# Attention block on one core: the weighted sum in two halves with a score between, odd maxima in halves, TensorE's bodies written out, the finished sum copied by ScalarE

## The chip, the cores and the metric

The kernel runs on one core of one Trainium2 chip. The metric is the device time of one execution in microseconds. TensorE (PE) multiplies matrices, VectorE (DVE), ScalarE (ACT) and GpSimd (POOL) work element by element, SyncE (SP) issues most DMAs. Each engine has a queue of its own and takes its instructions in order; engines wait for each other on semaphores. PEld is TensorE's weight load, which runs beside its matmuls.

## The reference

One transformer layer in fp32, post-norm, on x of 4 x 1024 x 256: attention with 16 heads of 16, rotary positions on half of each head, then a gated feed-forward block with int8 weights.

```python
q, k, v = (proj(wq), proj(wk), proj(wv))          # (b, 16, 1024, 16)
q, k = apply_rope(q, k, sin, cos)
att = softmax(einsum('bhqd,bhkd->bhqk', q, k) / sqrt(16), axis=-1)
y = einsum('bhqk,bhkd->bhqd', att, v)
x = layernorm(x + y.reshape(b, t, c) @ wo.T)
gate = silu((x @ w_gate) * s_gate);  up = (x @ w_up) * s_up
x = layernorm(x + ((gate * up) @ w_down) * s_down)
```

## The kernel before

Three phases follow each other. Phase 1 projects q, k and v for 8 chunks of 512 tokens, applies the rotation and stores q and k to DRAM in a high and a low part. Phase 2 is the attention. Phase 3 is the output projection, both norms and the feed-forward block, chunk by chunk.

Phase 2 takes the 64 pairs of batch and head in 16 groups of four heads (G = 4), two groups to a body, 8 bodies (BODIES). A body has 32 steps (STEPS): for each of its two groups and each of two chunks of 512 queries (QC), the eight key tiles of 128 keys (KT). Eight steps are called a chunk below. For one chunk the row maxima over all 1024 keys must be known before its scores, because the negative maximum is multiplied into the score as two extra rows of q. So in every step j two things run side by side on TensorE:

- Scores of the next key tile: four matmuls (`scores`, L527), one a head, 50 rows by 128 keys by 512 queries, each into one of three PSUM banks in turn (RING = 3). Score n waits for `exp_done` of the score three banks before it. ScalarE's `exps` (L824) turns each into `probs`, which has two sets of four; the four of a step wait for `pv_done` of the sum two key tiles earlier.
- Maxima for the chunk after: two rows r = 2j+26 and 2j+27, each two matmuls of 512 keys (`max_scores`, L482) into `mscore[r % 2]`, which is two banks. VectorE's `row_max` (L991) reduces all 1024 columns to one maximum and frees the two banks (`mscore_free`).

A score and a maximum are issued together by `beside(m)`, m = 0 to 3. SCORE_HEAD and MAX_HEAD give the heads such that the two use different halves of the array's rows (heads 0 and 1 lie in rows 0 to 63, heads 2 and 3 in rows 64 to 127). With n = 4(j+1)+m+1, the score of `beside(2)` is the fourth of key tile j+1, and that of `beside(3)` is the first of key tile j+2.

The weighted sum `times_v` (L613) of key tile j waits for all four of its exponentials. It is four matmuls, one a head, over 128 keys, each with 32 columns of weights (16 of v, 16 of ones for the row sums) and 512 queries, into four groups of 32 partitions of one bank, `pv`. In fp32 each call is two weight loads and two passes of the matmul, so a call of `times_v` is recorded as 8 and 8. After eight key tiles the sum is finished, VectorE's `copy_o` (L1077) copies `pv` to `o_sb` and counts `pv_free`; for that TensorE waits before the next chunk's first `times_v`, and SP's `store_o` waits for it too and issues five DMAs.

The order on TensorE in step j is `beside(0)`, `beside(1)`, `times_v`, `beside(2)`, `beside(3)`. In the fifth step of a chunk a transpose of the maxima (`transpose_max`, L491) stands behind `times_v`. On VectorE, the fourth step of a chunk has the two splits of the maxima behind the even row (`split_max_first` L1001, `split_max` L1005), the fifth `copy_rows` (L1013), the eighth `copy_o`, each between the even and the odd row. In the last body the steps 4, 5 and 6 have an inversion of row sums behind the odd row (`invert`, L1071). From its step 19 on there are no maxima left, and step 22 and 28 take matmuls of phase 3 in.

SP issues the loads of the next group's keys (`load_k`, L299, six DMAs) and queries (`load_q`, L308) when the scores that use the old ones are done. TensorE waits for them at the step whose row r begins a new chunk. The first seven bodies are a loop (`pe.Fori`), the last is written out; ScalarE, VectorE, GpSimd and SP have the same form.

Of the kernel before, what the change touches and what calls it, by code (L numbers as in the profile page):

```python
# [5 lines left out]
def build_attention_ffn_block(nc, x_nat, x_cols, w_qkv, w_out, rope_cos, rope_sin,  # L6
# [17 lines left out]
    P = 128  # L24
# [36 lines left out]
    SCORE_HEAD = (2, 0, 1, 3)  # L61
# [17 lines left out]
    with ctx:  # L79
# [37 lines left out]
        mx = sb("mx", [P, 2, MPC], fp32)  # L117
        mx_parts = sb("mx_parts", [P, P], fp32r)
# [98 lines left out]
        mscore_full = sem("mscore_full")  # L217
# [250 lines left out]
        def _(pe):  # L468
# [6 lines left out]
            def max_scores(i, r, half):  # L475
# [4 lines left out]
                if half == 0:  # L480
                    pe.wait_ge(mscore_free[r % 2], MPG * i + r // 2)
# [4 lines left out]
                if half == 1:  # L486
                    ins.then_inc(mscore_full, 1)
# [120 lines left out]
            def times_v(t, rt):  # L608

                p, kt = (rt // (QC * KT)) % 2, rt % KT  # L610
                pe.wait_ge(exp_done, G * (t + 1))
                for n, h in enumerate(SCORE_HEAD):
                    ins = nc.tensor.matmul(pv[2 * HD * h:2 * HD * (h + 1), :], v_ones[p][:, kt, h, :],  # L613
                                           probs[:, rt % 2, n, :], start=(kt == 0), stop=(kt == KT - 1),
                                           skip_group_check=True)
                ins.then_inc(pv_done, 1)

            first_scores(0)
            first_scores(1)
            max_scores(0, FIRST_MAX, 0)  # L620
            first_scores(2)
            max_scores(0, FIRST_MAX, 1)
# [3 lines left out]
            max_scores(0, FIRST_MAX + 1, 1)  # L626

# [19 lines left out]
            def phase2(i, last):  # L647
                for j in range(STEPS):
# [4 lines left out]
                    r = 2 * j + LEAD  # L653
                    ahead = not (last and r >= 2 * MPG)
                    if ahead and r % MPC == 0:
                        p, qc = (r // MPG) % 2, (r // MPC) % QC
                        if qc == 0:
                            pe.wait_ge(k_loaded[p], STACK_LOAD * (i + 1 + (r // MPG) // 2))
                        pe.wait_ge(q_loaded[p][qc], STACK_LOAD * (i + 1 + (r // MPG) // 2))

                    def beside(m):
# [4 lines left out]
                        if ahead:  # L666
                            max_scores(i, r + m // 2, m % 2)
# [8 lines left out]
                    times_v(t, j)  # L676
# [5 lines left out]
                    beside(2)  # L682
                    beside(3)
                    if last and j == ATTN0_STEP:

                        for k in range(2):
                            pe.wait_ge(mscore_free[k], GROUPS * MPG // 2)
# [5 lines left out]
            with pe.Fori(0, BODIES - 1) as i:  # L693
                phase2(i, False)
            phase2(BODIES - 1, True)
# [105 lines left out]
        def _(act):  # L801
# [74 lines left out]

            def phase2(i, last):
                for j in range(STEPS):
                    t = STEPS * i + j
                    if not (last and j == STEPS - 1):  # L880

                        act.wait_ge(pv_done, START + t)
                        exps(t + 1, j + 1)
                    if last and j == Y0_STEP:
                        y_high(0)
# [83 lines left out]
        def _(dve):  # L969
# [17 lines left out]
            def row_max(i, r):  # L987

                dve.wait_ge(mscore_full, 2 * MPG * i + r + 1)
                at = MAX_HEAD[r % G] * TPC + (r % MPC) // G  # L990
                nc.vector.tensor_reduce(out=mx[:, (r // MPC) % 2, at:at + 1], in_=mscore[r % 2],  # L991
                                        axis=AX.X, op=ALU.max).then_inc(mscore_free[r % 2], 1)
# [4 lines left out]
            def split_max_first(c, rc):  # L997

                for k in range(2):
                    dve.wait_ge(mscore_free[k], MPC // 2 * (c + 1))  # L1000
# [72 lines left out]
            def copy_o(i, k):  # L1073

                dve.wait_ge(pv_done, START + KT * (4 * i + k + 1))
                dve.wait_ge(o_stored[k % 2], START + O_STORE * (2 * i + k // 2))
                nc.vector.tensor_copy(o_sb[:, k % 2, :], pv).then_inc(pv_free, 1)  # L1077

            def phase2(i, last):
                for j in range(STEPS):  # L1080
                    more = not (last and j // KT == STEPS // KT - 1)
                    c = j // KT + 1
                    for r in (2 * j + LEAD, 2 * j + LEAD + 1):
                        if not (last and r >= 2 * MPG):
                            row_max(i, r)
                        if j % KT == KT - 1 and r % 2 == 0 and not (last and j == STEPS - 1):
                            copy_o(i, j // KT)

# [361 lines left out]
```

## Time and profile before

| | |
|---|---|
| Median of 3 runs | 1019.89 us (1019.18 to 1035.2) |
| The profiled execution | 1029.12 us |
| Its span, first to last instruction | 1027.3 us |
| Mean granted clock of TensorE, as a share | 0.986 |
| Busy: PE, PEld, DVE, ACT, POOL | 984.4, 528.1, 817.9, 677.7, 216.4 us |

Busy times are unions of an engine's instructions. A matmul's end is modelled, so TensorE's busy time holds waiting too: in a row of the timeline a start is measured, a length is not for PE. A row of the timeline may merge several instructions (x8). Where an idle time is shown in brackets, it is the engine's, with what released it. The chain of waits goes back from the last instruction, at each step to what released it.

### The profile page before, as it was taken

Reading aid. Unit: us, or ns where it says so; the run is one execution under the profiler, and the core shown is the slowest. Engines: PE = TensorE matmul, PEld = TensorE weight load, DVE = VectorE, ACT = ScalarE, POOL = GpSimd, SP = SyncE. Lnnn points to the kernel's source line nnn. Section 1 sums busy time; section 2 is a strip of 40 time slices with the busy share of each in tenths; the row PEclk is TensorE's granted clock in tenths of the full one; section 3 lists DMA queues with packets and bytes.
Section 4 is the critical chain, followed back from the end, with each engine's and each line's share of the span. In section 5 each row is a group of like instructions: output and inputs, shape, how many; then the busy total and the mean of one; then the engine's idle time right before and its main releaser. Section 6 shows DMA issues by size and latency. Waiting matters only on the chain.

```text
span 1027.3 us, 19887 instructions
## 1 busy us (share of the span) xinstructions
PE 984.4 (96%) x5895; PEld 528.1 (51%) x5895; DVE 817.9 (80%) x1023; ACT 677.7 (66%) x1273; POOL 216.4 (21%) x166
## 2 busy tenths in 40 slices
PE   8999999999999999999999999999999999999995
PEld 6877533333333333333333333333342688888884
DVE  4368899999999999999999999999942466666665
ACT  3332677777777777777777777777776445545542
POOL 4754400000000000000000000000001456666643
PEclk9999999999999999999999999999996899999999
DMA  7894213403133032230331304313202222222001
GB/s 268 235 315 172 84 30 51 69 21 53 40 55 52 22 53 48 43 55 22 52 56 38 52 22 67 52 27 61 76 7 67 70 65 83 82 82 75 28 21 42
DMA packets 47730, 72.16 MB, mean 70 GB/s; under 512 B 9808, under 2 KB 21712, under 8 KB 47696
## 3 DMA queue, kind: packets, MB, share of 16 engines
q1 hardware_dynamic: 43184, 67.15, 28.0%
q10 hardware_dynamic: 4512, 4.59, 1.3%
q8 instruction: 18, 0.29, 0.1%
q14 instruction: 16, 0.13, 0.0%
HBM read 45.49 MB, written 25.69 MB: 69 GB/s over the span
## 4 chain that ended last, share of the span: by engine, by line
PE 74%; ACT 13%; DVE 5%; issue 4%; DMA 2%; POOL 1%; SPq 0%; DVEq 0%; POOLq 0%; ACTq 0%
PE ps L613 25%; PE ps L527 24%; ACT probs L824 12%; PE ps L711 8%; PE ps L751 5%; PE ps L553 4%; PE ps L635 2%; PE ps L482 2%; PE ps L560 2%; DMA q_parts<-parts 1%; DVE mx L991 1%; PE ps L643 1%; DVE fused L1168 1%; PE ps L491 1%; DVE x L1127 1%
## 5 line engine op out<-in xcount | busy, mean ns | idle before, releaser
L991 DVE TENSOR_REDUCE mx<-ps 128x1 f32<-128x1024 f32 x512 | 602.3, 1217 | 43.0 <-PE ps L482 42.9
L824 ACT ACTIVATE probs<-ps 128x512 f32<-128x512 f32 x1024 | 529.2, 603 | 155.8 <-PE ps L527 155.8
L482 PE MATMUL ps<-k_stack,q_stack 48*128 48x512 f32 x1024 | 396.4, 467 | 2.2 <-DVE mx L991 2.1
L527 PE MATMUL ps<-q_stack,k_stack 50*128 50x512 f32 x1024 | 377.8, 450 | 19.9 <-ACT probs L824 3.5
L527 PEld LDWEIGHTS ps<-q_stack,k_stack 50*128 50x128 f32 x1024 | 168.9, 185 | 308.7 <-ACT probs L824 278.1
L613 PE MATMUL ps<-probs,v_ones 128*32 128x512 f32 x2048 | 277.1, 613 | 0.7 <-ACT probs L824 0.7
L482 PEld LDWEIGHTS ps<-k_stack,q_stack 48*128 48x128 f32 x1024 | 164.9, 184 | 31.5 <-DVE mx L991 14.1
L1264 POOL COPY v_ones<-v_all 128x512 f32 (+1 forms) x16 | 9.8, 614 | 572.1 <-PE ps L613 572.1
L1168 DVE SCALAR_TENSOR_TENSOR fused<-ps,su_sb,silu 128x512 f32<-128x512 f32 x64 | 47.3, 747 | 69.6 <-ACT silu L901 52.1
L1353 POOL TENSOR_TENSOR f_lo<-fused,f_hi 128x512 fp32r<-128x512 f32 x64 | 84.4, 1320 | 61.8 <-ACT f_hi L906 60.8
L906 ACT ACTIVATE f_hi<-fused 128x512 fp32r<-128x512 f32 x64 | 40.4, 631 | 67.1 <-DVE fused L1168 67.1
L613 PEld LDWEIGHTS ps<-probs,v_ones 128*32 128x32 f32 x2048 | 40.5, 108 | 64.8 <-ACT probs L824 47.6
L901 ACT ACTIVATE silu<-ps,sg_sb 128x512 f32<-128x512 f32 x64 | 43.4, 679 | 36.7 <-PE ps L711 31.9
L711 PE MATMUL ps<-x1t_hi,wg_sb 128*128 128x512 f32 x128 | 41.7, 408 | 0.0
L711 PE MATMUL ps<-x1t_hi,wu_sb 128*128 128x512 f32 x128 | 40.6, 399 | 0.0
L711 PE MATMUL ps<-x1t_lo,wu_sb 128*128 128x512 f32 x128 | 40.6, 399 | 0.0
L711 PE MATMUL ps<-x1t_lo,wg_sb 128*128 128x512 f32 x128 | 40.6, 398 | 0.0
L836 ACT ACTIVATE parts<-ps 128x512 fp32r<-128x512 f32 x16 | 9.6, 598 | 44.9 <-PE ps L553 36.3
L751 PE MATMUL ps<-wd_sb,f_lo 128*128 128x256 f32 x256 | 36.4, 280 | 1.0 <-POOL f_lo L1353 1.0
L751 PE MATMUL ps<-wd_sb,f_hi 128*128 128x256 f32 x256 | 36.9, 281 | 0.0
L751 PEld LDWEIGHTS ps<-wd_sb,f_hi 128*128 128x128 f32 x256 | 34.1, 188 | 1.9 <-issue 0.4
L751 PEld LDWEIGHTS ps<-wd_sb,f_lo 128*128 128x128 f32 x256 | 33.0, 188 | 1.2 <-issue 1.2
(96 smaller groups left out, 797.7 us busy)
## 6 DMA issues: line engine op xcount, KB each, us to landing
k_stack<-k_parts SPq DMA_DIRECT2D x96, 128.0 KB, 4.5
q_stack<-q_parts SPq DMA_DIRECT2D x192, 64.0 KB, 4.7
q_parts<-parts SPq DMA_DIRECT2D x16, 512.0 KB, 3.6
k_parts<-parts SPq DMA_DIRECT2D x16, 512.0 KB, 3.1
x_raw<-x_cols SPq DMA_DIRECT2D x8, 512.0 KB, 5.7
y_raw<-o_sb SPq DMA_DIRECT2D x128, 32.0 KB
y_in<-y_raw SPq DMA_DIRECT2D x16, 256.0 KB
r_in<-row_rinv SPq DMA_DIRECT2D x16, 256.0 KB
```

Source lines behind the costliest of these rows:

```text
L482: ins = nc.tensor.matmul(mscore[r % 2][:, half * NB:(half + 1) * NB], q_stack[p][at, qc, h, qt * P:(qt + 1) * P], k_stack[p][at, h, half * ...
L527: nc.tensor.matmul(score_bank(n), k_stack[p][at, h, kt * P:(kt + 1) * P], q_stack[p][at, qc, h, :], start=True, stop=True).then_inc(score_ ...
L553: ins = nc.tensor.matmul(p1_bank[b], w[:, k, cols], x[:, k, :], start=(m == 0), stop=(m == len(passes) - 1))
L613: ins = nc.tensor.matmul(pv[2 * HD * h:2 * HD * (h + 1), :], v_ones[p][:, kt, h, :], probs[:, rt % 2, n, :], start=(kt == 0), stop=(kt == ...
L711: ins = nc.tensor.matmul(acc, w[:, k, cols], x[:, k, :], start=(high and k == 0), stop=(not high and k == KC - 1))
L751: ins = nc.tensor.matmul(down_ps[:, t * C:(t + 1) * C], f[:, o, t * P:(t + 1) * P], wd_sb[:, o, :], start=(m == 0), stop=(m == 2 * OT - 1))
L824: nc.scalar.activation(probs[:, rt % 2, h, :], score_bank(G * rt + h), ACT.Exp, scale=SCALE)\
L901: nc.scalar.activation(silu[:, o % 2, :], g_ps[o % 2], ACT.Silu, scale=sg_sb[:, o:o + 1])\
L906: nc.scalar.activation(f_hi[s][:, o, :], fused[:, o % 2, :], ACT.Copy).then_inc(f_hi_done, 1)
L991: nc.vector.tensor_reduce(out=mx[:, (r // MPC) % 2, at:at + 1], in_=mscore[r % 2], axis=AX.X, op=ALU.max).then_inc(mscore_free[r % 2], 1)
L1168: nc.vector.scalar_tensor_tensor(out=fused[:, o % 2, :], in0=u_ps[o % 2], scalar=su_sb[:, o:o + 1], in1=silu[:, o % 2, :], op0=ALU.mult, o ...
L1353: nc.gpsimd.tensor_tensor(f_lo[s][:, o, :], fused[:, o % 2, :], f_hi[s][:, o, :].bitcast(fp32), ALU.subtract)\
```

## The change

Six edits. (1) `times_v` is called twice a step, `times_v(t, j, 0)` for the first 256 queries and `times_v(t, j, 1)` for the others, with `beside(2)` between and `beside(3)` behind the second. Only the first waits for the exponentials, only the second counts `pv_done`. (2) The maxima move by a quarter of a step: `beside(m)` now takes the halves in the order even second half, odd first, odd second, next even first. The wait for a new chunk's keys and queries moves with them from the step's start into `beside`. (3) An odd row is reduced in two halves of 512 columns into `mx_half`, each half with a semaphore count of its own, so that each bank is freed by itself; `split_max_first` first joins the halves of all eight odd rows by an elementwise maximum and waits for that. (4) SCORE_HEAD becomes (0, 1, 2, 3). (5) The eight bodies of TensorE are written out; the other engines keep their loops. (6) `copy_o` goes from VectorE to ScalarE, behind the exponentials of the eighth step of a chunk.

```diff
@@ -58,7 +58,7 @@
...
     MAX_HEAD = (2, 0, 3, 1)
-    SCORE_HEAD = (2, 0, 1, 3)
+    SCORE_HEAD = (0, 1, 2, 3)
     RING = 3
@@ -115,6 +115,7 @@
...
         mx = sb("mx", [P, 2, MPC], fp32)
+        mx_half = sb("mx_half", [P, 2, MPC // 2, 2], fp32)
         mx_parts = sb("mx_parts", [P, P], fp32r)
@@ -214,7 +215,7 @@
...
         v_ready = sem("v_ready")
-        mscore_full = sem("mscore_full")
+        mscore_full, mhalf_full, mx_joined = sem("mscore_full"), sem("mhalf_full"), sem("mx_joined")
         mscore_free = [sem(f"mscore_free{k}") for k in range(2)]
@@ -477,13 +478,17 @@
...
                 at, h = max_rows(r)
-                if half == 0:
-                    pe.wait_ge(mscore_free[r % 2], MPG * i + r // 2)
+                if r % 2 == 0 and half == 0:
+                    pe.wait_ge(mscore_free[0], MPG * i + r // 2)
+                if r % 2 == 1 and r > 1:
+                    pe.wait_ge(mscore_free[1], 2 * MPG * i + 2 * (r // 2) + half - 1)
                 ins = nc.tensor.matmul(mscore[r % 2][:, half * NB:(half + 1) * NB],
...
                                        start=True, stop=True)
-                if half == 1:
+                if r % 2 == 1:
+                    ins.then_inc(mhalf_full, 1)
+                elif half == 1:
                     ins.then_inc(mscore_full, 1)
@@ -605,25 +610,29 @@
...
-            def times_v(t, rt):
+            def times_v(t, rt, part):
                 p, kt = (rt // (QC * KT)) % 2, rt % KT
-                pe.wait_ge(exp_done, G * (t + 1))
+                cols = slice(part * CH // 2, (part + 1) * CH // 2)
+                if part == 0:
+                    pe.wait_ge(exp_done, G * (t + 1))
                 for n, h in enumerate(SCORE_HEAD):
-                    ins = nc.tensor.matmul(pv[2 * HD * h:2 * HD * (h + 1), :], v_ones[p][:, kt, h, :],
-                                           probs[:, rt % 2, n, :], start=(kt == 0), stop=(kt == KT - 1),
+                    ins = nc.tensor.matmul(pv[2 * HD * h:2 * HD * (h + 1), cols], v_ones[p][:, kt, h, :],
+                                           probs[:, rt % 2, n, cols], start=(kt == 0 and part == 0), stop=(kt == KT - 1),
                                            skip_group_check=True)
-                ins.then_inc(pv_done, 1)
+                if part == 1:
+                    ins.then_inc(pv_done, 1)
             first_scores(0)
+            max_scores(0, FIRST_MAX, 0)
             first_scores(1)
-            max_scores(0, FIRST_MAX, 0)
+            max_scores(0, FIRST_MAX, 1)
             first_scores(2)
-            max_scores(0, FIRST_MAX, 1)
             first_scores(3)
...
             max_scores(0, FIRST_MAX + 1, 1)
+            max_scores(0, FIRST_MAX + 2, 0)
@@ -650,21 +659,22 @@
...
                         pe.wait_ge(k_ones[1], 1)
-                    r = 2 * j + LEAD
-                    ahead = not (last and r >= 2 * MPG)
-                    if ahead and r % MPC == 0:
-                        p, qc = (r // MPG) % 2, (r // MPC) % QC
-                        if qc == 0:
-                            pe.wait_ge(k_loaded[p], STACK_LOAD * (i + 1 + (r // MPG) // 2))
-                        pe.wait_ge(q_loaded[p][qc], STACK_LOAD * (i + 1 + (r // MPG) // 2))
...
                             scores(i, n, last)
-                        if ahead:
-                            max_scores(i, r + m // 2, m % 2)
+
+                        r, half = divmod(2 * (2 * j + LEAD) + 1 + m, 2)
+                        if last and r >= 2 * MPG:
+                            return
+                        if r % MPC == 0 and half == 0:
+                            p, qc = (r // MPG) % 2, (r // MPC) % QC
+                            if qc == 0:
+                                pe.wait_ge(k_loaded[p], STACK_LOAD * (i + 1 + (r // MPG) // 2))
+                            pe.wait_ge(q_loaded[p][qc], STACK_LOAD * (i + 1 + (r // MPG) // 2))
+                        max_scores(i, r, half)
@@ -673,26 +683,26 @@
...
                         pe.wait_ge(pv_free, START + 4 * i + j // KT)
-                    times_v(t, j)
+                    times_v(t, j, 0)
                     if j % KT == 4 and not (last and j == STEPS - 4):
...
                     beside(2)
+                    times_v(t, j, 1)
                     beside(3)
...
                         for k in range(2):
-                            pe.wait_ge(mscore_free[k], GROUPS * MPG // 2)
+                            pe.wait_ge(mscore_free[k], (k + 1) * GROUPS * MPG // 2)
                         pe.wait_ge(wo_split, 2)
...
-            with pe.Fori(0, BODIES - 1) as i:
-                phase2(i, False)
-            phase2(BODIES - 1, True)
+            for i in range(BODIES):
+                phase2(i, i == BODIES - 1)
@@ -874,6 +884,12 @@
...
+            def copy_o(i, k):
+
+                act.wait_ge(pv_done, START + KT * (4 * i + k + 1))
+                act.wait_ge(o_stored[k % 2], START + O_STORE * (2 * i + k // 2))
+                nc.scalar.activation(o_sb[:, k % 2, :], pv, ACT.Copy).then_inc(pv_free, 1)
+
             def phase2(i, last):
@@ -881,6 +897,8 @@
...
                         exps(t + 1, j + 1)
+                        if j % KT == KT - 1:
+                            copy_o(i, j // KT)
                     if last and j == Y0_STEP:
@@ -986,10 +1004,17 @@
...
-                dve.wait_ge(mscore_full, 2 * MPG * i + r + 1)
                 at = MAX_HEAD[r % G] * TPC + (r % MPC) // G
-                nc.vector.tensor_reduce(out=mx[:, (r // MPC) % 2, at:at + 1], in_=mscore[r % 2],
-                                        axis=AX.X, op=ALU.max).then_inc(mscore_free[r % 2], 1)
+                if r % 2 == 0:
+                    dve.wait_ge(mscore_full, MPG * i + r // 2 + 1)
+                    nc.vector.tensor_reduce(out=mx[:, (r // MPC) % 2, at:at + 1], in_=mscore[0],
+                                            axis=AX.X, op=ALU.max).then_inc(mscore_free[0], 1)
+                else:
+                    for half in range(2):
+                        dve.wait_ge(mhalf_full, 2 * (MPG * i + r // 2) + half + 1)
+                        nc.vector.tensor_reduce(out=mx_half[:, (r // MPC) % 2, at, half:half + 1],
+                                                in_=mscore[1][:, half * NB:(half + 1) * NB],
+                                                axis=AX.X, op=ALU.max).then_inc(mscore_free[1], 1)
@@ -997,7 +1022,10 @@
...
                 for k in range(2):
-                    dve.wait_ge(mscore_free[k], MPC // 2 * (c + 1))
+                    dve.wait_ge(mscore_free[k], (k + 1) * MPC // 2 * (c + 1))
+                nc.vector.tensor_tensor(mx[:, rc % 2, 0:MPC // 2], mx_half[:, rc % 2, :, 0], mx_half[:, rc % 2, :, 1],
+                                        ALU.max).then_inc(mx_joined, 1)
+                dve.wait_ge(mx_joined, c + 1)
                 nc.vector.tensor_scalar(mx_part[0], mx_halves(rc), -1.0, None, ALU.mult).then_inc(mx_step, 1)
@@ -1070,12 +1098,6 @@
...
-            def copy_o(i, k):
-
-                dve.wait_ge(pv_done, START + KT * (4 * i + k + 1))
-                dve.wait_ge(o_stored[k % 2], START + O_STORE * (2 * i + k // 2))
-                nc.vector.tensor_copy(o_sb[:, k % 2, :], pv).then_inc(pv_free, 1)
-
             def phase2(i, last):
@@ -1083,9 +1105,6 @@
...
                             row_max(i, r)
-                        if j % KT == KT - 1 and r % 2 == 0 and not (last and j == STEPS - 1):
-                            copy_o(i, j // KT)
-
                         if j % KT == 3 and more and r % 2 == 0:
...
                             split_max(4 * i + c, c)
```

## Rows read from the trace of the kernel before

**Rows 1.** The page, part 4: shares of the chain that ended last, by engine.
```profile
PE 74%; ACT 13%; DVE 5%; issue 4%; DMA 2%; POOL 1%; SPq 0%; DVEq 0%; POOLq 0%; ACTq 0%
```

**Rows 2.** Windows: busy us of each engine (count), then granted clock, DMA share, GB/s.
```profile
780.00:800.00 20.00, 18.71 (x62) 5.60 (x62) 1.23 (x1) 9.32 (x18) 2.35 (x1) 0.51 0.11 31
```

**Rows 3.** Chain of waits around 400 us: start us, length us, what.
```profile
402.55 0.44 PE ps L527
...
403.02 0.60 ACT probs L824
...
403.67 0.50 PE ps L527
```

**Rows 4.** Timeline, all engines: start us, length us, engine, line, operation [idle before].
```profile
401.05 0.50 PE L527 MATMUL ps<-q_stack,k_stack 50*128 50x512 f32 x1
...
401.49 0.16 PEld L613 LDWEIGHTS ps<-probs,v_ones 128*32 128x32 f32 x8 [0.25 <-ACT probs L824]
...
402.49 0.50 PE L527 MATMUL ps<-q_stack,k_stack 50*128 50x512 f32 x1
...
402.82 0.39 PE L527 MATMUL ps<-q_stack,k_stack 50*128 50x512 f32 x1
...
403.02 2.06 ACT L824 ACTIVATE probs<-ps 128x512 f32<-128x512 f32 x4 [0.55 <-PE ps L527]
403.06 0.40 PE L527 MATMUL ps<-q_stack,k_stack 50*128 50x512 f32 x1
...
403.67 0.18 PEld L527 LDWEIGHTS ps<-q_stack,k_stack 50*128 50x128 f32 x1 [0.40 <-ACT probs L824]
```

**Rows 5.** Timeline of TensorE in the last body, without maxima: two weighted sums.
```profile
770.11 1.06 PE L613 MATMUL ps<-probs,v_ones 128*32 128x512 f32 x8
...
772.71 1.06 PE L613 MATMUL ps<-probs,v_ones 128*32 128x512 f32 x8
```

**Rows 6.** Timeline of TensorE in the last body, beside the inversions.
```profile
720.83 0.39 PE L482 MATMUL ps<-k_stack,q_stack 48*128 48x512 f32 x1
721.15 1.06 PE L613 MATMUL ps<-probs,v_ones 128*32 128x512 f32 x8
```

**Rows 7.** Timeline of TensorE at the lower clock: a weighted sum, the next pair.
```profile
784.73 1.93 PE L613 MATMUL ps<-probs,v_ones 128*32 128x512 f32 x8
786.59 1.22 PE L527 MATMUL ps<-q_stack,k_stack 50*128 50x512 f32 x2
```

**Rows 8.** Timeline of TensorE, one chunk earlier: first weighted sum after a transpose.
```profile
380.39 1.06 PE L613 MATMUL ps<-probs,v_ones 128*32 128x512 f32 x8
```

**Rows 9.** Timeline of VectorE: first split of the maxima, next maxima.
```profile
397.49 0.16 DVE L1001 TENSOR_SCALAR mx_parts<-mx 128x16 fp32r<-128x16 f32 x1
...
397.81 2.36 DVE L991 TENSOR_REDUCE mx<-ps 128x1 f32<-128x1024 f32 x2
```

**Rows 10.** Timeline of VectorE in the last body, without idle time.
```profile
719.27 2.29 DVE L991 TENSOR_REDUCE mx<-ps 128x1 f32<-128x1024 f32 x2
721.48 0.94 DVE L1071 RECIPROCAL sums_sb<-sums_sb 128x128 f32<-128x128 f32 x1
722.34 2.29 DVE L991 TENSOR_REDUCE mx<-ps 128x1 f32<-128x1024 f32 x2
...
726.48 0.68 DVE L1077 COPY o_sb<-ps 128x512 f32<-128x512 f32 x1
727.07 4.60 DVE L991 TENSOR_REDUCE mx<-ps 128x1 f32<-128x1024 f32 x4
```

**Rows 11.** ScalarE's copy after the last body: duration ns min/median/max, first and last start.
```profile
L894 ACT ACTIVATE o_sb<-ps x1: 597/597/597, 800.2 to 800.2; 128x512 f32<-128x512 f32 x1
```

**Rows 12.** Key loads: issue on SP's queue (timeline); the page's issues, KB, landing us.
```profile
405.62 2.69 SPq L299 DMA_DIRECT2D k_stack<-k_parts  x6
...
k_stack<-k_parts SPq DMA_DIRECT2D x96, 128.0 KB, 4.5
```

**Rows 13.** Weight loads of the weighted sum: duration ns min/median/max, first and last start.
```profile
L613 PEld LDWEIGHTS ps<-probs,v_ones x2048: 106/109/153, 113.8 to 798.2; 128*32 128x32 f32 x187
```

## What the change does to the time: a prediction

> **What bounds the kernel now.** I read the page first. Its chain is three quarters TensorE and 13% ScalarE [rows 1], although TensorE's busy share is 96%: matmul ends are modelled, so busy TensorE is not full TensorE, and a ScalarE share in the chain means that TensorE waits for ScalarE. The granted clock in windows came next: near 0.5 from 780 to 800 us [rows 2], the lower level of 1.2 GHz, where the attention has no maxima left and TensorE had worked with gaps before. Then came the chain of the stretch around 400 us, in order of time [rows 3]. It repeats one pattern every 2.6 us: a score (0.44), the exponential that reads it (0.60, and 0.05 to what it releases), a second score (0.50), and behind that the weighted sum (1.00 [rows 4]) and the next such score. Nearly all of the 256 steps have this pattern.
>
> The names come from the code. In step j the score of `beside(2)` is the fourth of its key tile. The scores have three banks, so `beside(1)` of the next step writes the bank that this score's exponential must first read, and `times_v` behind it needs the same exponential. `beside(2)` stands behind `times_v`. So there is a loop: `beside(2)`, fourth exponential, `beside(1)`, `times_v`, `beside(2)`. The timeline of TensorE shows the hole: after `beside(0)` at 403.06 the weight load of `beside(1)` waits until 403.67, 0.40 us of it put down to L824 [rows 4]. Two stretches exclude other causes. In the last steps, which have no maxima, a step still takes 2.60 us with VectorE nearly idle [rows 5]; there the body is already written out without a loop, so the loop itself costs no time that shows. And TensorE's own work from `beside(2)` to `beside(1)` is only 0.33+0.24+0.24.
>
> **What the change does to that loop.** `beside(2)` now stands after half of `times_v`. The loop becomes 0.44+0.60+0.05+0.44 plus half a weighted sum, with 0.57 for it (below) 2.1 us: no longer the slowest thing. Then TensorE's own sum decides, or VectorE's.
>
> **TensorE's step.** Let h be the time of one half of `times_v`, from its first weight load to that of the pair after it. The pairs keep their price: with SCORE_HEAD (0,1,2,3) and the maxima a quarter step later, each score still meets a maximum of the other 64 rows, so both run side by side as now. A pair right after a weighted sum takes 0.33 (402.49 to 402.82) and the next 0.24 (402.82 to 403.06) [rows 4]. A pair that has not waited takes 0.32 before a weighted sum (720.83 to 721.15, a step in which VectorE had held TensorE before) [rows 6]. `beside(2)`, now between two halves, has its weights exposed in front and a weighted sum behind, as the waiting `beside(1)` has now: 0.44 (401.05 to 401.49) [rows 4]. So the step is 0.33+0.24+0.32+0.44 = 1.33, plus 2h.
>
> h is not in the trace; the whole is 1.00 (401.49 to 402.49) [rows 4]. At half the clock it is 1.86 (784.73 to 786.59) [rows 7]. What doubles is then 0.86, and 0.14 is fixed. A half has half of the first and all of the second: h = 0.43+0.14 = 0.57. The bounds are 0.50 (half of all, nothing fixed) and 0.68 (0.57 plus one weight load of 0.11 [rows 13]); I take 0.57, because it comes from two rows of the same instruction. The step is 1.33+1.14 = 2.47.
>
> The Trainium skill, TensorEngine Tiling, Key Properties, speaks against the change: switching the tiling mode drains TensorE, and the halves switch between the tiling of the pairs and that of the weighted sum four times a step in place of two. By that rule the 0.14 is paid twice, and the trace agrees that it is there; without the rule h would be 0.50 and the forecast the 966 us of the second rival.
>
> **Eight steps.** One chunk of eight steps with its transpose takes 21.10 now (380.39 to 401.49) [rows 4, 8], eight plain ones 20.85, so the transpose costs 0.25; it stays. After: 8 x 2.47 + 0.25 = 20.01, plus what VectorE adds.
>
> **VectorE.** Two full reductions take 2.21 (719.27 to 721.48) where nothing waits, and four 4.60, so 1.10 to 1.15 each [rows 10]; I take 1.13. A reduction over 512 is not in the trace. Half of a full one is 0.55; a copy of 128x512 out of the same memory takes 0.68 by itself and 0.59 to its successor (726.48 to 727.07) [rows 10]. I take 0.60, nearest to that successor's start, and keep 0.55 and 0.68. Per step 1.13+1.20 = 2.33 instead of 2.26. Per chunk there are besides the two splits of the maxima (0.32 [rows 9]), the join (another such small operation with a wait on itself, 0.17), and the copy of the rows (taken at 0.25); the 0.59 of `copy_o` goes away. Eight steps: 18.64+0.74 = 19.4, under TensorE's 20.0. But the 0.49 of splits and join comes at once, between the even maximum and the odd halves of step 3; behind it on VectorE stand both halves, and TensorE's `beside(1)` waits for the first. From the order, a first half ends some 0.4 us before `beside(1)` wants its bank (even maximum ready 0.5 after `beside(0)`, as an exponential is after its score; 1.13+0.60+0.1 later is 2.3; wanted at 2.47+0.24 = 2.7), so about 0.1 us is lost. Eight steps after: 20.1.
>
> **ScalarE.** Four exponentials take 2.06 of the step [rows 4]; the copy of the finished sum is 0.60 [rows 11], once in eight steps. In order it stands behind the fourth exponential and in front of the next group's four, and waits for the second half of the sum. Counted from `beside(0)`, `beside(2)` starts at 0.24+0.32+0.57 = 1.13, its exponential 0.53 behind it (402.49 to 403.02 [rows 3, 4]), which ends near 2.3; the second half runs from 1.57 to 2.14. So the copy ends near 2.9, and TensorE asks for `pv_free` at its next weighted sum, at 2.47+0.24+0.32 = 3.03. I cost it at nothing; without that cover it costs up to 0.6 per chunk. SP's `store_o` waits for the same count and keeps its place; its DMAs have 16 steps.
>
> **Loads.** The wait for keys and queries is a quarter step earlier. The key loads go out from 405.62 and take 2.69 to issue, and the median landing is 4.5 [rows 12]: 412.8, wanted near 416 now and 2 us sooner then. Hidden.
>
> **The sum.** 21.10 - 20.1 = 1.0 a chunk, 32 chunks: 31 us. The three inversions in the last body (0.86 each on VectorE, 721.48 to 722.34 [rows 10]) hold TensorE in VectorE's pace in either kernel, 2.21+0.86 = 3.07 now and 2.33+0.86 = 3.19 then; that takes back about 0.8. Gain 30 us. The profiled execution took 1029.1 us (span 1027.3 and 1.8 around it), so 999 for one like it. The runs have a median of 1019.9, 9.2 lower; the attention steps are not likely to differ, the half clock from 780 on may. I take the gain off the median: **990 us**.
>
> **Rivals.**
> - *The second pass's weight loads are no longer covered* (slower). Each weighted sum is two passes, and the eight weight loads are over 0.16 after the first [rows 4], long before the first pass of a whole sum ends. With half a pass the cover is about 0.22, still enough by that row. If not, one load (0.11 [rows 13]) shows in each half: h = 0.68, step 2.69, chunk 21.9, 26 us more than before: 1046. From h = 0.63 on the change loses, from 0.67 by over 2%. Chance 0.09.
> - *No fixed part*: h = 0.50, TensorE 2.33, and VectorE's 19.4 decides: gain 1.7 x 32 = 54, 966 us. Against it stands the clock comparison. Chance 0.07.
> - *VectorE becomes the bound*: halves at 0.68 and full ones at 1.15 give 2.51 x 8 + 0.74 = 20.8, gain 9: 1011 us. For it: VectorE is already at 2.3 of 2.6. Chance 0.13.
> - *The copy is not covered*: it ends 0.15 us before it is wanted by my count; late by all of 0.6, a chunk is 20.7, gain 13: 1007 us. Chance 0.09.
> - That the loop through the fourth exponential stays is excluded by the order: half a sum has left it.
>
> **How the numbers follow.** The forecast has 0.62. Its own range is 980 to 1005: h of 0.55 to 0.60 moves 256 steps by -10 and +15 us. Within it 0.09 lies above the 2% line, 999.5 us; 2% is about what a measurement of this kernel can tell from no change. Faster by over 2%: 0.53+0.07 = 0.60. Within 2%: 0.09+0.13+0.09 = 0.31. Slower: 0.09. The range 975 to 1020 holds the forecast, the VectorE and the copy case, 0.84.
>
> **What would show it.** Right: the weighted sum in two groups of eight records some 0.57 long each, its first halves 2.47 apart; no ScalarE piece in the chain of most steps; the 0.40 before `beside(1)` gone; reductions over 512 near 0.6 apart; a short wait of the maxima's weights for VectorE once a chunk. Wrong: h above 0.63; VectorE without idle time and TensorE's maxima waiting for it every step; weighted sums waiting for ScalarE's copy; the clock falling before 750 us.

## The result, and the profile after

The changed kernel takes 990.51 us (median of 4 executions, 989.23 to 990.98), beside 1019.53 for the kernel before. The ratio is 0.9714 [0.9697, 0.9731]: faster by 29 us, 990 having been predicted. The profiled execution takes 990.98 us with a span of 989.2. Between the two profiled executions lie 38 us, 9 more than between the medians: that of before has the stretch at half the clock [rows 2] and a mean clock of 0.986, while its executions of 1018 to 1020 us have 0.995 to 0.998. Ratios here leave out executions whose clock was disturbed, except that of e2, where three of the four were; medians are over all of a kernel.

The page of the changed kernel: the chain by engine, the instruction queue (packets, MB, share), and the two kinds of reductions (busy us, mean ns | idle before).

```profile
q8 instruction: 58, 0.95, 0.4%
...
PE 91%; DVE 4%; issue 2%; ACT 2%; DMA 1%; POOL 0%; DVEq 0%; POOLq 0%; ACTq 0%
...
L1015 DVE TENSOR_REDUCE mx_half<-ps 128x1 f32<-128x512 f32 x512 | 327.2, 680 | 0.2 <-PE ps L485 0.2
...
L1010 DVE TENSOR_REDUCE mx<-ps 128x1 f32<-128x1024 f32 x256 | 312.9, 1222 | 10.6 <-PE ps L485 2.7
```

ScalarE's share of the chain was 13% [rows 1] and is 2%: in most steps TensorE no longer waits for exponentials. VectorE's two reductions of an odd row are 680 ns each as records, but overlap at their ends, as the next view shows.

The timeline of the changed kernel around 400 us, all engines (start us, length us, engine, line, operation, in brackets the idle time before):

```profile
386.49 0.64 PE L620 MATMUL ps<-probs,v_ones 128*32 128x256 f32 x8
...
395.84 0.60 ACT L891 ACTIVATE o_sb<-ps 128x512 f32<-128x512 f32 x1
...
396.60 0.64 PE L620 MATMUL ps<-probs,v_ones 128*32 128x256 f32 x8
...
401.54 0.64 PE L620 MATMUL ps<-probs,v_ones 128*32 128x256 f32 x8
402.10 0.49 PE L532 MATMUL ps<-q_stack,k_stack 50*128 50x512 f32 x1
...
402.54 0.64 PE L620 MATMUL ps<-probs,v_ones 128*32 128x256 f32 x8
403.10 0.50 PE L532 MATMUL ps<-q_stack,k_stack 50*128 50x512 f32 x1
...
403.44 0.39 PE L532 MATMUL ps<-q_stack,k_stack 50*128 50x512 f32 x1
...
403.68 0.40 PE L532 MATMUL ps<-q_stack,k_stack 50*128 50x512 f32 x1
...
403.90 1.23 DVE L1010 TENSOR_REDUCE mx<-ps 128x1 f32<-128x1024 f32 x1
404.00 0.64 PE L620 MATMUL ps<-probs,v_ones 128*32 128x256 f32 x8
...
405.04 0.16 DVE L1026 TENSOR_TENSOR mx<-mx_half 128x8 f32<-128x8 f32 x1
405.24 0.18 DVE L1029 TENSOR_SCALAR mx_parts<-mx 128x16 fp32r<-128x16 f32 x1
...
405.45 0.18 DVE L1033 SCALAR_TENSOR_TENSOR mx_parts<-mx,mx_parts 128x16 fp32r<-128x16 f32 x1
405.55 1.29 DVE L1015 TENSOR_REDUCE mx_half<-ps 128x1 f32<-128x512 f32 x2
...
406.30 0.18 PEld L485 LDWEIGHTS ps<-k_stack,q_stack 48*128 48x128 f32 x1 [0.20 <-DVE mx_half L1015]
...
406.72 0.64 PE L620 MATMUL ps<-probs,v_ones 128*32 128x256 f32 x8
```

One step is the distance of two first halves, 401.54 to 404.00: 2.46, in the order first half 0.56, pair 0.44, second half 0.56, three pairs 0.34, 0.24 and 0.32. The two odd halves from 405.55 take 1.29 together, less the 0.68 of one record: their starts are 0.6 apart. The wait before `beside(1)` (0.40, [rows 4]) is gone. One chunk is 386.49 to 406.72: 20.23, in place of 21.10 [rows 4, 8]. 0.87 times 32 chunks is 28 of the 29 us. ScalarE's copy of the sum ends at 396.44, and the weighted sum that needs it starts at 396.60, as far behind the one before it (2.47) as in any other step.

Another 0.25 is still lost once a chunk: in the fourth step VectorE does join and splits (405.04 to 405.55), so the first odd half starts late, and the weights of `beside(1)` wait for its bank until 406.30. Waits of the changed kernel (us in total, times, longest us):

```profile
PEld ps L485 <- DVE mx_half L1015: 6.6, 31, 0.5
```

31 times, once a chunk but for the last.

The windows of the changed kernel (busy us and count of each engine, then granted clock, DMA share, GB/s): the clock holds up to the feed-forward part, where before had 0.51 [rows 2].

```profile
755.00:780.00 25.00, 24.05 (x153) 16.44 (x153) 9.08 (x20) 15.94 (x27) 11.37 (x8) 1.00 0.30 84
780.00:803.00 23.00, 21.44 (x140) 19.38 (x140) 12.61 (x25) 9.85 (x16) 15.06 (x11) 1.00 0.21 62
```

### The profile page after: what moved, and what is told of

Read it like the earlier page. It is cut to its first block, busy times and chain, and to the rows that moved or that the text cites. A ratio compares the mean times of both kernels' runs of the same rounds, so it can differ in the third digit from the quotient of the medians.

```text
span 989.2 us, 23172 instructions
## 1 busy us (share of the span) xinstructions
PE 967.0 (98%) x7943; PEld 532.4 (54%) x7943; DVE 823.6 (83%) x1280; ACT 696.7 (70%) x1304; POOL 216.7 (22%) x166
## 4 chain that ended last, share of the span: by engine, by line
PE 91%; DVE 4%; issue 2%; ACT 2%; DMA 1%; POOL 0%; DVEq 0%; POOLq 0%; ACTq 0%
PE ps L620 28%; PE ps L532 28%; PE ps L721 9%; PE ps L485 7%; PE ps L558 6%; PE ps L761 5%; PE ps L565 2%; PE ps L644 2%; PE ps L652 1%; PE ps L496 1%; DVE x L1146 1%; DVE fused L1187 1%; PE ps L575 1%; ACT probs L834 1%; ACT silu L919 1%
## 5 line engine op out<-in xcount | busy, mean ns | idle before, releaser
L532 PE MATMUL ps<-q_stack,k_stack 50*128 50x512 f32 x1024 | 373.5, 445 | 1.3 <-ACT probs L834 1.3
L485 PE MATMUL ps<-k_stack,q_stack 48*128 48x512 f32 x1024 | 371.8, 447 | 0.3
L1015 DVE TENSOR_REDUCE mx_half<-ps 128x1 f32<-128x512 f32 x512 | 327.2, 680 | 0.2 <-PE ps L485 0.2
L620 PE MATMUL ps<-probs,v_ones 128*32 128x256 f32 x4096 | 327.0, 391 | 0.5 <-ACT probs L834 0.4
L1010 DVE TENSOR_REDUCE mx<-ps 128x1 f32<-128x1024 f32 x256 | 312.9, 1222 | 10.6 <-PE ps L485 2.7
L620 PEld LDWEIGHTS ps<-probs,v_ones 128*32 128x32 f32 x4096 | 80.7, 108 | 151.2 <-issue 137.5
```

The lines of the kernel that those rows point to most:

```text
L485: ins = nc.tensor.matmul(mscore[r % 2][:, half * NB:(half + 1) * NB], q_stack[p][at, qc, h, qt * P:(qt + 1) * P], k_stack[p][at, h, half * ...
L532: nc.tensor.matmul(score_bank(n), k_stack[p][at, h, kt * P:(kt + 1) * P], q_stack[p][at, qc, h, :], start=True, stop=True).then_inc(score_ ...
L620: ins = nc.tensor.matmul(pv[2 * HD * h:2 * HD * (h + 1), cols], v_ones[p][:, kt, h, :], probs[:, rt % 2, n, cols], start=(kt == 0 and part ...
L1015: nc.vector.tensor_reduce(out=mx_half[:, (r // MPC) % 2, at, half:half + 1], in_=mscore[1][:, half * NB:(half + 1) * NB], axis=AX.X, op=AL ...
```

## The experiments

The theory: the 30 us come from the loop of waits through the fourth exponential, which the halves of the sum open; the other edits only keep what would otherwise be lost. Rival theories: another edit brings the gain by itself (odd halves, written-out bodies, the copy), or the price of a half is not 0.57 with a fixed part. Ratios are to the kernel before, with the 95% interval.

### The sum undivided in the changed kernel: e1_whole_sum

```diff
-                cols = slice(part * CH // 2, (part + 1) * CH // 2)
+                cols = slice(0, CH)
...
                     beside(2)
-                    times_v(t, j, 1)
                     beside(3)
...
```

> The changed kernel with the weighted sum undivided behind the second pair of a step; quarter shift, halved odd maxima, written-out bodies and ScalarE's copy stay. Theory (the loop of fourth exponential, next score, whole sum, next fourth score sets the pace): the step is back at 2.60, a chunk at about 21.1, 1019 us (1014 to 1022). Rival (VectorE's earlier release of banks or the copy's move brought the gain, and TensorE has no hole of its own): stays within 5 us of 990.

Measured: 1.0012 [0.9972, 1.0053], 1023.55 us, 1.5 above the range expected. All other edits together bring nothing. The chain of waits of this kernel in order of time (start us, length us, what):

```profile
395.15 0.44 PE ps L532
...
395.62 0.61 ACT probs L832
...
396.26 0.49 PE ps L532
...
396.77 1.00 PE ps L620 x8
397.76 0.44 PE ps L532
```

That is the pattern of before [rows 3], 397.76 - 395.15 = 2.61: the loop is back with the whole sum. Of the other edits, the quarter step of the maxima and the order of heads were not undone one by one.

### The halves alone, in the loop: e2_halves_alone

```diff
...
-                    times_v(t, j)
+                    times_v(t, j, 0)
...
                     beside(2)
+                    times_v(t, j, 1)
                     beside(3)
```

> The kernel before with the weighted sum in halves around the third pair, and nothing else: maxima not shifted, odd rows whole, VectorE copies, TensorE in a loop. Theory: the odd row is complete only with the fourth pair, now behind the second half, at 2.13+0.56 = 2.7 after the first pair; its reduction of 1.13 frees both banks at 3.9, and the next third pair wants them at 1.13+2.47 = 3.6. TensorE waits for VectorE in every step, 2.78 a step, a chunk near 22.5, about 1064 us, slower than before. Rival (the halves alone carry the gain, VectorE follows): 990 to 1000.

Measured: 1.164 [1.149, 1.179], a median of 1190.5 us and 1141.9 in the profiled execution, more than expected by 126 and 78 us. The step is 2.85, and at each of the six ends of TensorE's loop at which it turns back there is an interval of about 8.2 us between two weighted sums, with a lower clock for 10 to 27 us after. I had not seen the loop as a price; the runs below take the two apart.

### The loop put back into the changed kernel: e5_loop

```diff
-            for i in range(BODIES):
-                phase2(i, i == BODIES - 1)
+            with pe.Fori(0, BODIES - 1) as i:
+                phase2(i, False)
+            phase2(BODIES - 1, True)
```

> The changed kernel with TensorE's first seven bodies in a loop again, so that its waits go through registers. Theory: the register instructions run beside the matmuls as in the kernel before and only the seven loop ends can show, at a microsecond each at most: 990 to 997. Rival (with the hole in the step gone there is nothing to hide them, some 6 instructions of 0.03 us a step): 0.1 to 0.2 a step, 1013 to 1035 us.

Measured: 1.046 [1.037, 1.055], 1082.39 us. Both expectations were wrong. Within a body the step is 2.467 as without the loop, so addresses in registers cost nothing; the loss is at the six loop ends at which the seven turns go back. TensorE's timeline of this kernel at one of them:

```profile
200.08 0.79 PE L532 MATMUL ps<-q_stack,k_stack 50*128 50x512 f32 x1 [5.80 <-issue]
```

Its windows there; its instruction queue on the page, and from 190 to 201 us (packets, MB, share):

```profile
190.00:200.00 10.00, 4.28 (x44) 1.52 (x36) 4.48 (x6) 4.65 (x9) 0.62 (x1) 0.84 0.82 120
...
200.00:207.00 7.00, 6.92 (x38) 2.52 (x38) 4.25 (x5) 3.26 (x6) 0.00 (x0) 0.50 0.11 21
```

```profile
q8 instruction: 76, 1.25, 0.5%
...
q8 instruction: 2, 0.03, 1.5%
```

TensorE stands still for 5.80 us and waits for nothing that the views show; the interval between the two sums is 7.5 to 8.0 at the six ends, where 1.47 is due. The granted clock is 0.50 behind it, the level of 1.2 GHz, for 10 to 27 us. The profiled execution (1067.25 us) takes 76 us more than that of the changed kernel, and the two ratios lie as far apart (the medians 92): 13 an end, 6.4 of hole and about as much at the lower clock.

The views leave branches out, but the trace has their records, and these name what TensorE stands for: its branch at the end of this loop (L704) takes 5.94 to 6.44 us each of the six times that it turns back, and 0.08 at the last, when it goes on. In before the same branch (L693) takes 0.22 to 0.24. The instruction queue moves 76 packets, where the changed kernel moves 58 for eight bodies written out and before 18 with its loop, none of them from 200 to 700 us. 76 is 18 more than every body once: the longer body is fetched anew on each turn, and three packets more at each of the six ends. A packet has 16 KB (0.95 MB for 58). Six bodies more make 24 packets more when before is written out (42, e8), so its body has four packets, which stay held; the changed body has six, which do not.

The Trainium skill, Runtime: NRT & Kernel Launch, Instruction fetch mechanics, says that prefetch goes straight on, and that a taken branch whose target lies outside the window of two pages forces a fetch of that page before execution goes on; the trace agrees on the fetch, with two packets moved in this hole. It differs on the window: four packets of 16 KB stay held in before, and here the measurement decides. That page's advice to write code out is right for this body and worth nothing for that of before (next run). The hole lies where SP has just issued the next loads and the DMA share is 0.82; whether that makes it longer was not tried.

### The kernel before, written out: e8_before_written_out

```diff
-            with pe.Fori(0, BODIES - 1) as i:
-                phase2(i, False)
-            phase2(BODIES - 1, True)
+            for i in range(BODIES):
+                phase2(i, i == BODIES - 1)
```

> The kernel before with TensorE's bodies written out and nothing else. Theory (at the loop ends of the kernel before no step is longer than another, so the loop costs it nothing): 1017 to 1021. Rival (the loop costs each kernel what it cost the changed one with its loop, some 6 us at each of seven ends): about 975 to 980.

Measured: 1.0013 [0.9975, 1.0052], 1019.99 us. Before's loop costs nothing that can be seen. Its body has 32 matmuls and weight loads a step, with the halves 48.

### The kernel before with two bodies a turn: e10_two_bodies

```diff
-            with pe.Fori(0, BODIES - 1) as i:
-                phase2(i, False)
+            with pe.Fori(0, (BODIES - 2) // 2) as i:
+                phase2(2 * i, False)
+                phase2(2 * i + 1, False)
+            phase2(BODIES - 2, False)
             phase2(BODIES - 1, True)
```

> The kernel before, weighted sum whole, but TensorE's loop takes two bodies at a turn (three turns, then two bodies written out). Theory (a loop whose body has grown too long for what TensorE keeps of its instructions must fetch them anew at the loop's end): a hole of about 6 us at each of the loop's two ends, more blocks of instructions fetched than the 18 of before, 1030 to 1050 us. Rival (the holes come with the halves or with waits on registers that have no slack, not with the length of the body): no hole, 1017 to 1021.

Measured: 1.016 [1.011, 1.021], 1035.98 us. No halves are in it, and its two loop ends have the hole: intervals of 7.32 and 7.02 instead of 2.61, with the lower clock for 13.7 us behind each. Timeline of TensorE, and its waits:

```profile
284.73 0.79 PE L527 MATMUL ps<-q_stack,k_stack 50*128 50x512 f32 x1 [4.33 <-issue]
```

```profile
PE ps L527 <- issue: 8.4, 2, 4.3
```

The branch takes 5.20 and 4.92 us, and the queue moves 51 packets, before 18. So the length of the body makes the hole, and nothing in the halves.

### The halves alone, written out: e9_halves_written

The edit of e2 with that of e8.

> The kernel before with the weighted sum in halves and TensorE's bodies written out, maxima, odd rows and copy as before. Theory (without the loop ends what remains is TensorE waiting for VectorE's whole odd rows, 1.47+1.38 = 2.85 a step in the profile of the halves alone): a chunk near 23, 1075 to 1090 us. Rival (the loop ends and the lower clock behind them were all of the loss): 990 to 1000.

Measured: 1.053 [1.047, 1.059], 1083.04 us. Three of its five executions take 1073 to 1083, 1077 on average; the profiled one of e2 takes 65 us more, which is the price of its loop ends. The timeline of this kernel shows why the halves alone lose:

```profile
502.83 0.18 PEld L482 LDWEIGHTS ps<-k_stack,q_stack 48*128 48x128 f32 x1 [0.38 <-DVE mx L994]
...
504.39 2.35 DVE L994 TENSOR_REDUCE mx<-ps 128x1 f32<-128x1024 f32 x2 [0.49 <-PE ps L482]
...
505.67 0.18 PEld L482 LDWEIGHTS ps<-k_stack,q_stack 48*128 48x128 f32 x1 [0.19 <-DVE mx L994]
```

Now TensorE waits for VectorE and VectorE for TensorE in most steps, here for 0.38 and 0.19 and for 0.49: the row's two banks come free only together, and the step is 2.85. So the halves alone lose, and the rest without them (e1, 1.0012) brings nothing: the gain needs both.

### Odd rows whole in the changed kernel: e3_odd_whole

```diff
-                    for half in range(2):
-                        dve.wait_ge(mhalf_full, 2 * (MPG * i + r // 2) + half + 1)
-                        nc.vector.tensor_reduce(out=mx_half[:, (r // MPC) % 2, at, half:half + 1],
-                                                in_=mscore[1][:, half * NB:(half + 1) * NB],
...
+                    dve.wait_ge(mhalf_full, MPG * i + r // 2 + 1)
+                    nc.vector.tensor_reduce(out=mx[:, (r // MPC) % 2, at:at + 1], in_=mscore[1],
...
```

> The changed kernel, but odd rows are reduced whole, over 1024 columns, and both banks freed at once. Theory: the odd row is complete at 1.69 after the first pair, reduced at 2.85, the banks seen free at 2.9, and the next second pair wants its first bank at 2.71; it waits, its weights then show (0.44 in place of 0.32), and the step goes round a loop of 0.56+1.13+0.09+0.44+0.57 = 2.79: a chunk near 22.6, about 1066 us. Rival (VectorE's shorter time, 2.26 in place of 2.33, lets it keep up): 985 to 992.

Measured: 1.0567 [1.0471, 1.0662], 1081.06 us, 15 above what was expected, most of it because the step is 2.84 and not 2.79. The same wait in the timeline, 505.67 - 502.83 = 2.84:

```profile
502.40 0.18 PEld L485 LDWEIGHTS ps<-k_stack,q_stack 48*128 48x128 f32 x1 [0.32 <-DVE mx L1014]
...
502.83 0.64 PE L620 MATMUL ps<-probs,v_ones 128*32 128x256 f32 x8
...
503.96 1.23 DVE L1014 TENSOR_REDUCE mx<-ps 128x1 f32<-128x1024 f32 x1 [0.39 <-PE ps L485]
...
505.67 0.64 PE L620 MATMUL ps<-probs,v_ones 128*32 128x256 f32 x8
```

VectorE has less to do here (one reduction in place of two, no join) and the kernel is 90 us slower: the odd halves are worth their earlier release, not time on VectorE.

### The copy of the sum on VectorE: e4_copy_vector

```diff
-                        if j % KT == KT - 1:
-                            copy_o(i, j // KT)
...
+                        if j % KT == KT - 1 and r % 2 == 0 and not (last and j == STEPS - 1):
+                            copy_o(i, j // KT)
```

The first lines are ScalarE's, the others VectorE's.

> The changed kernel with the copy of the finished sum back on VectorE, where it was: between the even and the odd row of a chunk's eighth step. Theory: the sum now ends with its second half, 2.2 after the first pair, while the even row is reduced at 1.63, so VectorE waits and then copies 0.6; the odd halves start at 2.85, the first bank is free at 3.5, wanted at 2.71: 0.8 lost a chunk, 26 us, about 1016. Rival (VectorE has the room, the copy is covered there too): 990 to 993.

Measured: 1.0025 [0.9987, 1.0063], 1025.78 us, 10 more than expected. Timeline, all engines, and the waits between 150 and 700 us:

```profile
417.88 0.69 DVE L1097 COPY o_sb<-ps 128x512 f32<-128x512 f32 x1 [0.58 <-PE ps L620]
...
418.49 1.28 DVE L1007 TENSOR_REDUCE mx_half<-ps 128x1 f32<-128x512 f32 x2
...
419.23 0.18 PEld L485 LDWEIGHTS ps<-k_stack,q_stack 48*128 48x128 f32 x1 [0.95 <-DVE mx_half L1007]
```

```profile
PEld ps L485 <- DVE mx_half L1007: 31.4, 52, 1.1
```

The copy now waits 0.58 for the second half of the sum and runs 0.69, with the odd halves queued behind it. The interval to the next chunk's first half grows from 1.47 to 2.47 and 2.59: 1.0 to 1.1 in 31 chunks is some 33 us, the whole gain. I had expected 0.8. The wait and the copy come as I had counted them; but from the start of the first odd half (418.49) to the load of the weights that wait for its bank (419.23) it is 0.74 and not 0.65, and a pair that has waited takes 0.42 and not 0.32.

### Quarters: e7_quarters

```diff
-                cols = slice(part * CH // 2, (part + 1) * CH // 2)
+                cols = slice(part * CH // 4, (part + 1) * CH // 4)
```

with one quarter behind each of the four pairs; those lines are left out here.

> The changed kernel with the weighted sum in four quarters of 128 queries, one behind each pair. Theory (each group of the sum between pairs has a fixed 0.14, and each pair between two groups takes 0.44): a quarter is 0.21+0.14 = 0.36, the step 4 x (0.44+0.36) = 3.2, 0.72 more than with halves: 256 steps, about 1170 us. Rival (the fixed part belongs to the whole sum, or is hidden when TensorE never waits): below 1050.

Measured: 1.158 [1.150, 1.167], 1182.54 us. TensorE's timeline of this kernel:

```profile
501.55 0.43 PE L620 MATMUL ps<-probs,v_ones 128*32 128x128 f32 x8
501.90 0.50 PE L532 MATMUL ps<-q_stack,k_stack 50*128 50x512 f32 x1
502.34 0.43 PE L620 MATMUL ps<-probs,v_ones 128*32 128x128 f32 x8
502.69 0.50 PE L532 MATMUL ps<-q_stack,k_stack 50*128 50x512 f32 x1
```

A quarter takes 0.35 and its pair 0.44; four times 0.785 is 3.14, and the step is 3.15. By the fixed part of the prediction a quarter is 0.215+0.14 = 0.355. The line through whole, half and quarter is thus the one that the two clocks gave.

### The join and the splits spread: e6_splits_spread

```diff
+                        if j % KT == 2 and more and r % 2 == 1:
+                            join_max(4 * i + c, c)
                         if j % KT == 3 and more and r % 2 == 0:
                             split_max_first(4 * i + c, c)
+                        if j % KT == 3 and more and r % 2 == 1:
                             split_max(4 * i + c, c)
```

> The changed kernel with the three small operations on the maxima spread over VectorE's order: the join behind the odd row of the chunk's third step, the first split behind the even row of the fourth, the second split behind its odd row. Theory (the 0.25 us that a chunk loses in its fourth step is this burst, which makes TensorE wait for the first odd half): the loss goes, 0.25 x 31 = 8 us, 982 to 984, and no pair waits for VectorE. Rival (the loss comes from the transpose and the copy of the rows, or VectorE is at its bound in any order): 989 to 992.

Measured: 0.9629 [0.9575, 0.9683], 984.74 us, 6 us better than the changed kernel by the medians and 9 by the ratios. Timeline of VectorE, and the waits:

```profile
407.61 0.17 DVE L1026 TENSOR_TENSOR mx<-mx_half 128x8 f32<-128x8 f32 x1
...
408.85 0.17 DVE L1031 TENSOR_SCALAR mx_parts<-mx 128x16 fp32r<-128x16 f32 x1
...
410.12 0.16 DVE L1035 SCALAR_TENSOR_TENSOR mx_parts<-mx,mx_parts 128x16 fp32r<-128x16 f32 x1
```

```profile
PEld ps L485 <- DVE mx_half L1015: 0.9, 3, 0.4
```

The three small operations are 1.25 apart, a reduction behind each, and the wait is 0.9 us in all instead of 6.6. By the starts of its sums a chunk is 19.98 to 20.00, where it was 20.23: the stall of 0.25 a chunk (31 of them 8 us) was theirs.

### A narrower transpose on top: e11_narrow_turn

```diff
-                nc.tensor.transpose(dst[:, 0:P], mx_parts[:, :].bitcast(fp32), ident_f[:, :])\
+                nc.tensor.matmul(dst[0:PARTS * MPC, 0:P], mx_parts[:, 0:PARTS * MPC], ident_r[:, :],
...
```

> The changed kernel with the splits of the maxima spread over VectorE's order, and the transpose of the maxima made as a product of their 32 columns with an identity matrix in the one-pass type, in the same tiling of the array as the weighted sum that stands before it, in place of a full 128x128 transpose. Theory (the 0.26 that the transpose takes a chunk are mostly the changes of tiling): 0.15 less a chunk, 5 us under the spread kernel, 977 to 980. Rival (the 0.26 is the transpose itself): 981 to 985.

The edit of e6 is in it too. Measured: 0.9651 [0.9608, 0.9693], 982.58 us, not told apart from e6. TensorE's timeline: one turn still takes 0.20, where it was 0.26.

```profile
402.17 0.25 PE L497 MATMUL ps<-ident_r,mx_parts 128*32 128x128 f32 x1
402.37 0.49 PE L534 MATMUL ps<-q_stack,k_stack 50*128 50x512 f32 x1
```

I had expected 0.15 a chunk and it is 0.06, about 2 us in all: too little to be seen. What the rest of the 0.20 consists of stays open. e6 and e11 are the fastest versions of this case.

## Why the prediction was right, point by point

- **The bound.** Right: the loop through the fourth exponential was what a step waited for. e1 has all the rest and 2.61 again.
- **TensorE's step.** Right, 2.47 as predicted and measured, and term by term: 0.34, 0.24, 0.32 and 0.44 for the pairs, 0.56 to 0.57 for a half. The fixed part of 0.14, from two rows at the two levels of the clock, holds down to a quarter (e7). It belongs to the change between sum and pairs, not to the half: in the last step of the changed kernel, where both halves stand behind each other, the timeline of TensorE shows

```profile
762.75 1.07 PE L620 MATMUL ps<-probs,v_ones 128*32 128x256 f32 x16 [0.40 <-ACT probs L834]
```

  and the next phase's matmul 1.00 later, the price of a whole sum. That agrees with the rule on switching that the prediction named from the Trainium skill, TensorEngine Tiling, Key Properties, and the 0.56 excludes the rivals of no fixed part (0.50) and of uncovered weight loads of the second pass (0.68). Whether the 0.14 is the drain of that rule is not shown: the first weight load of a sum (0.11 [rows 13]), which nothing covers behind another operation, would fit as well, and no run parts the two.
- **The chunk.** Here a term was mis-sized: "so about 0.1 us is lost" to join and splits. Measured is 0.25. The first odd half ends about 0.16 late, and a pair that has waited then shows the load of its weights, about 0.10, which the prediction used elsewhere (0.44 for a pair that has waited) and left out here. The chunk is 20.23 instead of 20.1, 4 us in all; e6 removes the whole 0.25.
- **VectorE.** Two halves start 0.60 apart, as taken, between the bounds of 0.55 and 0.68. It is not the bound, but nothing may be put in its way: e3 and e4 each cost the whole gain or more, through the time at which a bank comes free and not through the sum of its work.
- **ScalarE's copy.** Covered, with 0.16 to spare where 0.15 was counted. Left on VectorE it costs 35 us (e4).
- **The written-out bodies.** Costed at nothing, on the ground that "the loop itself costs no time that shows". That is so for before (e8). For the changed body it is wrong: the loop would have cost 76 us (e5). The total holds only because the change doesn't keep the loop, and not by the reason given.
- **Inversions.** Steps of 2.93, 3.12 and 3.14 beside them, 3.19 predicted and 3.07, 3.06 and 3.06 before. The sums are the same, 9.19, so these three steps only miss the gain of the others: 0.4 us and not 0.8.
- **The total.** The 31 us of the chunks (1.0 x 32 is 32) came out as 28, the loss at the inversions is smaller than counted, and the medians differ by 29 where 30 was forecast. So some 1.4 us of the 29 lie outside these terms and were not traced, and that 990.51 is within 1 us of the forecast is in part luck. Taking the gain off the median and not off the profiled execution was needed, since the clock at 780 us is 1.00 after, as it seems to be in most executions of before.

## What to carry to other kernels

A loop of waits between engines is opened by placing half of an operation after the matmul that starts it, and its price, what it pays twice, can be read from the same instruction at two clock levels. Then look what each wait hands over next: here the bank released late, the copy in the queue of the engine that had become tight, and the body grown too long for its loop each take back as much as the change gives, or more. Edits that bring nothing alone can still be conditions, so test them by undoing one at a time as well as by doing one.

## What the runs showed of the hardware that was not expected

TensorE's loop of 32 steps has no price with 32 matmuls and weight loads a step (e8) and a hole with 48 a step (e5) or with twice the steps (e10): the branch that turns back takes 0.22 to 0.24 us in before, 5.94 to 6.44 in e5 and 4.92 to 5.20 in e10. Behind the hole the granted clock is at its lower level of 1.2 GHz for 10 to 27 us, which costs about as much again. And a transpose cut from 128 to 32 columns still takes 0.20 of 0.26 us (e11).
